# Sorted expert blocks of a two-layer AdaLN transformer: a down projection 320 columns wide that carries the LoRA down product, with the order of the block's steps rearranged

### Which function is being tuned?

```python
base_g = x @ base_gate            # (256 -> 896)
base_u = x @ base_up
for e in range(8):
    g = base_g + x @ gate_A[e] @ gate_B[e] * 0.25      # rank 64
    u = base_u + x @ up_A[e] @ up_B[e] * 0.25
    h = silu(g) * u
    oe = h @ base_down + h @ down_A[e] @ down_B[e] * 0.25   # 896 -> 256
    out = out + we[e][..., None] * oe
```

### Which lines change?

The LoRA down product and the base down product become one: `down_wide` holds for each chunk 64 columns of the block's expert (`down_A[e]`) beside the 256 base columns, copied in by ScalarE for each block (`wc`), at the left or at the right by turns; `yb` is 21 matmuls of 320 columns, and `tb` with its 14 matmuls and its reduction on VectorE is gone. ScalarE copies the 64 LoRA columns out of PSUM (`yb` part 2), and the product with `down_B` is a job of its own behind them (`db`). Block i+1 is transposed within block i's down product, the LoRA products of gate and up (`lg`, `lu`) are made two blocks ahead, and the additions of gate and up (`ag`, `au`) are apart in VectorE's order, with the weighted eviction between them. The down results alternate between banks 6 and 7. Up rows have four buffers instead of three, and GpSimd issues the gathers in another order and further ahead. `hks` is transposed in chunks 0 to 2 and 3 to 6 (`HCHUNKS`), `WIDE` is 384. To make room, `down_high` lies over `hT`, `xn` and `gate_bcast`, and the split of the base down weights waits until these are no longer used.

```diff
--- before.py
+++ after.py
@@ -57,6 +57,8 @@
 NT = B * TB
 NBLK = 2 * NT + E - 1
 ROWU = I1 + D
...
 
     def expert_blocks():
 
+        def bank(i):
+            return [6 + i % 2]
+
         def inputs(i):
             if i < NBLK:
-                job("xt", i, banks=[7])
+                job("xt", i, banks=bank(i + 1))
 
         def up(i):
             if i < NBLK:
-                job("lb", i, banks=[0, 1, 2, 3])
+                job("lg", i, banks=[0, 1])
+                job("ag", i, banks=[])
+                job("lu", i, banks=[2, 3])
+
+        def hidden(i):
+            if i < NBLK:
+                for q in range(2):
+                    job("ht", i, q, banks=[4 + q])
 
         inputs(0)
         up(0)
+        job("au", 0, banks=[])
         job("mu", 0, banks=[])
+        job("wc", 0, banks=[])
         inputs(1)
+        hidden(0)
+        job("hq", 0, banks=[])
+        up(1)
+        job("au", 1, banks=[])
         for i in range(NBLK):
-            for q in range(2):
-                job("ht", i, q, banks=[4 + q])
-            up(i + 1)
-            job("tb", i, banks=[7])
+            job("yb", i, 0, banks=bank(i))
             if i + 1 < NBLK:
                 job("mu", i + 1, banks=[])
-            job("yb", i, 0, banks=[6])
-            job("tt", i, banks=[7])
-            job("yb", i, 1, banks=[6])
             inputs(i + 2)
-            job("yb", i, 2, banks=[6])
+            if i + 1 < NBLK:
+                job("wc", i + 1, banks=[])
+            job("yb", i, 1, banks=bank(i))
+            hidden(i + 1)
+            job("yb", i, 2, banks=bank(i))
+            if i + 1 < NBLK:
+                job("hq", i + 1, banks=[])
+            if i + 2 < NBLK:
+                job("lg", i + 2, banks=[0, 1])
+            job("tt", i, banks=[4])
+            if i + 2 < NBLK:
+                job("ag", i + 2, banks=[])
+                job("lu", i + 2, banks=[2, 3])
+            job("db", i, banks=bank(i))
+            if i + 2 < NBLK:
+                job("au", i + 2, banks=[])
 
     def before_attention(i):
...
@@ -422,9 +449,12 @@
 
 
...
-        xn = sb("xn", [P, 2, TB, D], F32)
-        gate = [None, sb("gate_bcast", [P, B, D], F32)]
...
+        silu1, h_ready = sem("silu1_ready"), sem("h_ready")
         scattered = sem("scattered")
         stored = sem("stored")
         dve_step, act_step, pool_step = sem("dve_step"), sem("act_step"), sem("pool_step")
@@ -725,6 +760,10 @@
         def base_stored(eng, kind, t):
             n = base_no[kind, t]
             eng.wait_ge(brows_stored[n % 2], 16 * (n // 2 + 1))
+
+        def wide_columns(i):
+
+            return (0, 0, R1) if i % 2 == 0 else (R1, D, 0)
 
         def split_piece(n):
 
...
                                   start=n == 0, stop=n == 2 * NT - 1)
                 elif kind == "xt":
                     i, = key
+                    if i == 0:
+                        pe.wait_ge(expert_ready, 1)
+                    expert[i % 3] = nc.tensor.value_load(block_e[0:1, i:i + 1], min_val=0, max_val=E - 1)
                     pe.wait_ge(xtw_ready, i + 1)
                     for g in range(2):
                         last = nc.tensor.transpose(pb[:, g * P:(g + 1) * P], xtw[:, i % 2, g, :], small["identf"][:, :])
-                elif kind == "lb":
...
-                    expert[i % 2] = nc.tensor.value_load(block_e[0:1, i:i + 1], min_val=0, max_val=E - 1)
-                    after(pe, "xt", (i,))
-                    for g in range(2):
-                        for q in range(2):
...
-                                          start=d == 0, stop=d == 1)
+                    g = ("lg", "lu").index(kind)
+                    if g == 0:
+                        if i == 0:
+                            pe.wait_ge(wblo_ready, 2 * E)
+                        after(pe, "xt", (i,))
+                    for q in range(2):
+                        for d in range(2):
+                            last = mm(pt[:, 2 * g + q, 0:IH1], xas[:, d, g, :],
+                                      wbb[:, :, :, :].rearrange("p e g n -> p (e g n)")[
+                                          :, bass.ds(expert[i % 3] * (2 * I1) + (2 * g + q) * IH1, IH1)],
+                                      start=d == 0, stop=d == 1)
...
-                        for c in range(4 * q, min(4 * q + 4, IC1)):
-                            for d in range(2):
-                                last = mm(pb[:, 0:2 * R1].rearrange("p (w r) -> p w r", w=2),
-                                          hks[:, d, c, :], wdas[:, c, :, bass.ds(expert[i % 2] * R1, R1)],
-                                          start=c == 0 and d == 0, stop=c == IC1 - 1 and d == 1)
                 elif kind == "yb":
                     i, part = key
-                    if i == 0 and part == 0:
-                        pe.wait_ge(wdlo_ready, 1)
-                        pe.wait_ge(dblo_ready, 2)
-                    for c in (range(3), range(3, 5), range(5, IC1))[part]:
+                    lo, _, _ = wide_columns(i)
+                    if part == 0:
+                        pe.wait_ge(wide_ready, i + 1)
+                        if i == 0:
+                            pe.wait_ge(wdlo_ready, 1)
+                    if part < 2:
+                        after(pe, "ht", (i, part))
+                    for c in (range(3), range(3, IC1 - 1), range(IC1 - 1, IC1))[part]:
                         for n, (w, d) in enumerate(PARTS):
-                            last = mm(pt[:, 6, 0:D], hks[:, d, c, :], wds[:, w, c, :],
-                                             start=c == 0 and n == 0, stop=False)
-                    if part == 2:
-                        after(pe, "tt", (i,))
-                        for d in range(2):
-                            last = mm(pt[:, 6, 0:D], tks[:, d, :],
-                                      wdbs[:, :, :].rearrange("p e n -> p (e n)")[:, bass.ds(expert[i % 2] * D, D)],
-                                      start=False, stop=d == 1)
+                            last = mm(pb[:, 0:D + R1], hks[:, d, c, :], down_wide[w][:, c, lo:lo + D + R1],
+                                      start=c == 0 and n == 0, stop=c == IC1 - 1 and n == 2)
                 elif kind == "tt":
                     i, = key
-                    after(pe, "tb", (i,))
-                    last = nc.tensor.transpose(pb[:, 0:P], tsum[:, :], small["identf"][:, :])
...
+                elif kind == "db":
+                    i, = key
+                    _, _, y_at = wide_columns(i)
+                    if i == 0:
+                        pe.wait_ge(dblo_ready, 2)
+                    after(pe, "tt", (i,))
+                    for d in range(2):
+                        last = mm(pb[:, y_at:y_at + D], tks[:, d, :],
+                                  wdbs[:, :, :].rearrange("p e n -> p (e n)")[:, bass.ds(expert[i % 3] * D, D)],
+                                  start=False, stop=d == 1, skip_group_check=True)
                 last.then_inc(pe_jobs, 1)
 
...
+                elif kind == "wc":
                     i, = key
-                    act.wait_ge(g_ready, i + 1)
+                    _, t_at, _ = wide_columns(i)
+                    if i == 0:
+                        act.wait_ge(expert_ready, 1)
+                        act.wait_ge(dalo_ready, IC1)
+                        act.wait_ge(wdlo_ready, 1)
+                    if i >= 2:
+                        after_pe(act, "yb", (i - 2, 2))
+                    e = nc.scalar.value_load(block_e[0:1, i:i + 1], min_val=0, max_val=E - 1)
+                    at = t_at + (R1 if i % 2 else 0)
+                    for w in range(2):
+                        ins = nc.scalar.activation(down_wide[w][:, :, at:at + R1], wdas[:, :, w, bass.ds(e * R1, R1)], ACT.Copy)
+                    ins.then_inc(wide_ready, 1)
+                elif kind == "ag":
+                    i, = key
+                    after(act, "lg", (i,))
                     nc.scalar.activation(gu1[:, 0, :], gu1[:, 0, :], ACT.Silu).then_inc(silu1, 1)
-                elif kind == "ht":
-                    i, q = key
-                    after_pe(act, kind, key)
+                elif kind == "hq" or (kind == "ht" and key[1] == 0):
+                    i, q = key[0], int(kind == "hq")
+                    after_pe(act, "ht", (i, q))
                     if i:
-                        after_pe(act, "yb", (i - 1, 2))
-                    n = min(4, IC1 - 4 * q)
...
+                    nc.scalar.activation(hks[:, 0, HCHUNKS[q][0]:HCHUNKS[q][0] + n, :], pb[:, 0:n * P].rearrange("p (c s) -> p c s", c=n),
                                          ACT.Copy).then_inc(hhi_ready, 1)
                 elif kind == "tt":
                     i, = key
                     after_pe(act, kind, key)
                     if i:
-                        after_pe(act, "yb", (i - 1, 2))
-                    nc.scalar.activation(tks[:, 0, :], pb[:, 0:P], ACT.Copy, scale=LORA).then_inc(thi_ready, 1)
```

(98 more changed lines are left out.)

58 lines of the change are left out of this document (30 added, 28 removed).

### What does the profiler show before the change?

One profiled execution on the slowest core, in us unless ns is written; L12 is line 12 of the kernel. 1 busy time (PEld: TensorE's weight loads), 2 busy tenths in 40 slices (PEclk: granted clock), 3 DMA queues, 4 the chain that ended last, 5 costly groups with the idle time before them and its releaser, 6 DMA issues.

```text
span 757.9 us, 13060 instructions
## 1 busy us (share of the span) xinstructions
PE 681.0 (90%) x4732; PEld 585.0 (77%) x4732; DVE 524.1 (69%) x1003; ACT 320.5 (42%) x528; POOL 304.3 (40%) x352
## 2 busy tenths in 40 slices
PE   5959999979999898998999999787936999999993
PEld 2548888968888677877787888676836999999993
DVE  3778797686665775676868578595535777777772
ACT  1333543445544447437273734362731333333330
POOL 5231220015443553435133410001552777777751
PEclk9979999999999999999999999997967999999997
DMA  8452000000000000005200000566653667666652
GB/s 287 131 239 110 1 2 1 1 1 1 1 1 1 1 0 1 1 1 179 86 16 1 16 0 16 191 229 244 231 191 98 175 157 183 152 183 150 184 140 71
DMA packets 23265, 69.66 MB, mean 92 GB/s; under 512 B 3919, under 2 KB 9439, under 8 KB 22675
## 3 DMA queue, kind: packets, MB, share of 16 engines
q1 hardware_dynamic: 14002, 40.18, 15.2%
q0 software_dynamic: 9200, 28.65, 14.5%
HBM read 52.02 MB, written 17.84 MB: 92 GB/s over the span
## 4 chain that ended last, share of the span: by engine, by line
PE 37%; DVE 18%; issue 6%; DMA 3%; ACT 2%; POOL 1%; POOLq 0%; DVEq 0%; SPq 0%; ACTq 0%
PE psum L1085 5%; PE psum L1013 4%; DVE gate_up L1679 4%; DVE hidden L1689 3%; PE psum L1052 3%; PE psum L976 3%; PE psum L1093 2%; PE psum L1030 2%; PE psum L1113 2%; PE psum L903 2%; PE psum L1043 1%; PE psum L912 1%; PE psum L978 1%; PE psum L1074 1%; PE psum L964 1%
## 5 line engine op out<-in xcount | busy, mean ns | idle before, releaser
L1013 PE MATMUL psum<-hT_split,wgu_split 128*128 128x512 f32 x408 | 101.5, 398 | 1.6 <-issue 1.3
L1137 ACT ACTIVATE arena<-psum 96x1024 bf16<-96x1024 bf16 (+5 forms) x96 | 67.8, 739 | 55.7 <-PE psum L903 33.2
L1013 PEld LDWEIGHTS psum<-hT_split,wgu_split 128*128 128x128 f32 x408 | 74.8, 188 | 17.5 <-issue 2.4
L1215 ACT ACTIVATE arena<-psum 128x768 f32<-128x768 f32 x64 | 51.7, 809 | 78.7 <-PE psum L964 78.6
L976 PE MATMUL psum<-arena 128*128 128x256 f32 x256 | 78.6, 389 | 1.6 <-ACT arena L1215 1.6
L1811 POOL TENSOR_TENSOR wgu_split<-expert_weights,wgu_split 128x512 fp32r<-128x512 f32 (+1 forms) x34 | 43.7, 1287 | 89.9 <-ACT wgu_split L1251 89.9
L1113 PE MATMUL psum<-down_split,hidden_split 128*128 128x256 f32 x483 | 72.5, 291 | 0.0
L1475 DVE RECIPROCAL arena<-psum 64x256 f32<-64x256 f32 x32 | 56.3, 1759 | 15.6 <-PE psum L978 15.0
L1454 DVE TENSOR_REDUCE arena<-psum 128x2 f32<-128x512 f32 (+1 forms) x96 | 60.9, 679 | 6.1 <-PE psum L931 5.6
L1113 PEld LDWEIGHTS psum<-down_split,hidden_split 128*128 128x128 f32 x483 | 62.1, 190 | 0.0
L1030 PE MATMUL psum<-wd_split,hidden_split 128*128 128x256 f32 (+1 forms) x408 | 59.6, 296 | 1.0 <-DVE hidden_split L1574 1.0
(11 more groups left out here) (206 smaller groups left out, 1564.1 us busy)
## 6 DMA issues: line engine op xcount, KB each, us to landing
expert_weights<-in_wgu SPq DMA_DIRECT2D x1, 4224.0 KB, 12.7
lora_rows_dram<-lora_rows_out SPq DMA_DIRECT2D x8, 512.0 KB, 5.3
lora_b<-in_wb SPq DMA_DIRECT2D x8, 448.0 KB, 4.6
gate_rows_dram<-base_rows_out SPq DMA_DIRECT2D x8, 448.0 KB, 4.8
up_rows_dram<-base_rows_out SPq DMA_DIRECT2D x8, 448.0 KB, 2.9
expert_weights<-in_wmod SPq DMA_DIRECT2D x6, 512.0 KB, 7.3
expert_weights<-in_wd SPq DMA_DIRECT2D x1, 2176.0 KB, 18.5
expert_weights<-in_wbase SPq DMA_DIRECT2D x1, 1792.0 KB, 9.2
```

The source lines that it names most:

```text
L1013: last = mm(pb, wgs[:, n % 2, w, c, int(kind == "u"), :], hTs[:, d, c, :], start=t == 0, stop=t == len(terms) - 1)
L1137: nc.scalar.activation(dst, src, ACT.Copy).then_inc(done[kind], 1)
```

### How fast was the old version?

| | |
|---|---|
| median of 3 executions | 761.0 us (760.03 to 765.2) |
| the profiled execution | 759.67 us, span 757.9 us |
| busy share of the span | PE 90%, PEld 77%, DVE 69%, ACT 42%, POOL 40% |
| expert blocks: first and last matmul of `yb` (L1113) | 580.6 and 747.1 us |
| time from one block's scatter to the next (trace at 649 and 656 us) | 7.47 us |

### Faster or slower?

Faster: a run takes 1.3% less time than it did.

| | before | after |
|---|---|---|
| median of four executions, us | 760.9 (760.03 to 765.2) | 751.69 (750.33 to 753.19) |
| ratio, with its 95% interval | | 0.9866 (0.9832 to 0.9899) |
| the profiled execution, us | 759.67, span 757.9 | 753.19, span 751.4 |
| busy share: PE, PEld, DVE, ACT, POOL | 90, 77, 69, 42, 40% | 89, 75, 69, 47, 40% |

The change makes the kernel some 9 us faster. VectorE multiplies gate and up once in each block, and the starts of this product are used here as the clock of the blocks.

What follows compares the result with a forecast made beforehand. The prediction took a chain through VectorE, not TensorE's work, to bound each block at about 6.9 us. 22 intervals give back 12.5 us and the end loses about 1 us; it stated 748 us, range 740 to 757.

Steps and rivals of the forecast that it cites:

- TensorE's work: In each of the 23 expert blocks, TensorE's work falls from 7.3 to about 6.0 us.
- a chain through VectorE: Closing over two blocks, from last wide matmul by LoRA sum, ScalarE's copy, transpose, split, additions to product: 6.8 to 7.0 us.
- the end: At the kernel's end, about 1 us is lost, since the last LoRA sum comes later.
- 148 had been interpolated: In the base down product, a matmul of 320 columns takes about 148 ns; 0.45 us more for 21.
- 6.5 us of issues: In each expert block, GpSimd's issues remain as they are: the 7.47 us round less a 0.94 us wait.
- 22 intervals: Between the expert blocks, rounds of about 6.9 instead of 7.47 us give back 12.5 us in all.

### Why was the prediction right, and where it was short?

The prediction was 748 us (740 to 757) and the kernel took 751.7, from 760.9. It forecast that TensorE's work in each of the 23 blocks would fall from 7.3 to 6.0 us, that the round from block to block would nevertheless fall only from 7.47 to about 6.9 us, since a chain through VectorE would then set it, and that the end would lose 1 us.

**TensorE's work: right.** The 14 matmuls of the LoRA down product are gone, and nine wide matmuls took 1.29 us, 143 ns each (148 had been interpolated between 127 ns at 256 and 190 ns at 448 columns). A round holds 5.9 us of TensorE's work, by its timeline. With the product cut back to 256 columns and the LoRA columns multiplied in 14 matmuls of their own, in the changed order (and without the low part of `down_A`), the kernel took 764.5 us, against 761.4 before the change in the same comparison (ratio 1.002, 0.9989 to 1.0051): the gain comes from the work that the wide product takes from TensorE, not from the order alone.

**What sets the round: mostly right.** The round became 6.98 us (forecast 6.9), 1.1 us above TensorE's work. The main cause of the outcome, half a microsecond gained in each block where TensorE's work fell by 1.4, is the chain of one round: product on VectorE, transposes, splits, LoRA sum, gate addition, eviction, up addition, next product. Six of 21 wide matmuls left out (0.87 us) shortened the round by only 0.14 us, and TensorE then waited for the product. With the product made twice the round grew by 0.86 us and the kernel took 771.4 us in one execution, though VectorE had idle time; an operation of 0.42 us made twice beside the chain changed nothing (751.95 us). With the expert number read later (told below), VectorE's second low split of the hidden rows was cut from four chunks to one (0.69 to 0.29 us), which takes 0.4 us out of the chain and nothing from TensorE: the round fell by 0.17 us, from 6.83 to 6.67, and the time from 750.0 to 744.1 us; it fell no further as a second branch, by the LoRA sum, its transpose and ScalarE's copy, lies 0.2 us behind the first. The prediction had led the chain by this second branch. The one that ends last goes by the hidden rows: their transposes, ScalarE's copy and VectorE's low split (begun at 656.44 us, 0.69 us), behind which the split of the LoRA sum started at 657.05 us, though ScalarE's copy for it was done at 656.85 us.

**What the prediction didn't have: a stop of TensorE.** It put the chain alone at the round's length, 6.8 to 7.0 us. In fact the chain as such is 6.83 us, and 0.15 us more come from a path by TensorE: it stands for 0.5 to 0.7 us ahead of the transposes of the LoRA rows, where the change makes it read the block's expert number (the load alone has a median of 465 ns in its queue). With the number read where it was before the change, the stop was gone and the round 6.83 us. This path isn't TensorE's alone: of its 6.98 us, 5.9 are work, some 0.6 the stop, and 0.49 a wait for VectorE's split of the LoRA sum ahead of the down_B product. The two paths are 0.15 us apart, so taking out the stop alone brought no more than that; the low split cut short with the stop left in was not run.

**GpSimd: right in effect, by the wrong number.** The prediction had 6.5 us of issues in each round "as they are". They don't stay: the scatter went from 2.46 to 1.63 us, and the gather of the gate rows, 0.95 us before, takes 1.44. In each case the longer one is issued while VectorE's product of gate and up is running (scatter at 656.48 beside the product at 656.37 before the change, gather at 653.22 beside the product at 652.74 after it). A scatter of the kernel before that was issued ahead of the product, which started at 731.20 us, took 1.62 us like those of the kernel after:

```profile
730.06 1.62 POOL L1866 DMA_INDIRECT out_sums<-expert_out,block_target  x1 [0.17 <-issue]
```

GpSimd now waits 0.7 to 0.9 us in a round for VectorE's eviction, which leaves 6.2 us of its own, so it doesn't bound the round. The Trainium skill, "SBUF — State Buffer", section "SBUF: two separate sides", says that a VectorE operation with two inputs in SBUF and a GpSimd operation that reads SBUF want the same pair of ports, and that whichever starts first has the pair for its whole instruction. The trace fits this: the product has both inputs in SBUF, the indirect DMAs take their row numbers from SBUF tiles, the scatter grew by 0.83 us where the product had 0.97 us left to run, the gather by 0.49 where it had 0.61 left, and beside the splits and the gate addition, which read PSUM, the scatter took 1.63 us. No run moved the issue against the product by itself, so the cause isn't shown by an experiment; and with the product made twice, where a second product ran beside the rest of the gather, the gather took 1.44 us as well.

**The end: its own part right, the clock missing, which is the largest miss.** The term was 1 us, and the end behind the last product took 2.7 us more (21.9 against 19.2). One part is what was meant: the last LoRA sum is ready only behind the last wide matmul, and its copy, transpose, split and down_B product stand by themselves. Two variants whose clock stayed at 1.00 through the last block's products show its size: with the LoRA rows' low part made twice the end took 745.9 - 725.6 = 20.3 us, with the expert number read later 745.4 - 725.0 = 20.4 us, so 1.1 to 1.2 us more than before the change. The other part is TensorE's clock. The rows of busy time by stretch (us, PE, PEld, DVE, ACT, POOL, clock, DMA) of the kernel before, where it waits for the last splits, then of the kernel after, then of the variant with the low part made twice, and from the timeline of the kernel after the weight loads that begin and end three of the last wide matmuls:

```profile
740.00:745.00 5.00, 3.72 (x33) 3.49 (x32) 1.91 (x4) 0.98 (x2) 1.55 (x1) 1.00 0.26 31
```

```profile
729.00:734.00 5.00, 3.02 (x21) 2.36 (x19) 2.91 (x5) 2.43 (x6) 1.21 (x1) 1.00 0.24 26
734.00:739.00 5.00, 5.00 (x23) 4.82 (x23) 0.48 (x1) 0.00 (x0) 1.55 (x1) 0.66 0.23 26
```

```profile
725.00:730.00 5.00, 3.09 (x21) 2.43 (x19) 3.04 (x5) 2.56 (x7) 1.33 (x1) 1.00 0.25 26
730.00:735.00 5.00, 3.88 (x24) 3.46 (x24) 0.72 (x2) 0.55 (x2) 1.55 (x1) 1.00 0.23 28
```

```profile
735.47 0.33 PEld L1147 LDWEIGHTS psum<-down_wide_low,hidden_split 128*128 128x128 f32 x1
...
736.27 0.33 PEld L1147 LDWEIGHTS psum<-down_wide_low,hidden_split 128*128 128x128 f32 x1
```

Ahead of the last block's products TensorE was busy for only 3.02 of 5 us, waiting for the last splits; then the granted clock fell to a mean of 0.66, that is to the lower level of 1.2 GHz for part of the stretch, and three wide matmuls took 0.80 us (735.47 to 736.27) instead of 3 times 0.143 = 0.43. The last 21 took 4.7 us, against 21 times 0.143 = 3.0 at the full clock: about 1.7 us. The traces don't show what decides it: with the low part made twice TensorE was busy for 3.09 of 5 us at the same place and the clock stayed at 1.00, and in the variant with the low split cut short it was busy for 3.75 of 5 us and the mean clock fell to 0.66 behind it:

```profile
721.00:726.00 5.00, 3.75 (x25) 3.09 (x24) 3.09 (x6) 3.22 (x7) 1.55 (x1) 1.00 0.24 30
726.00:731.00 5.00, 4.58 (x21) 4.58 (x22) 0.77 (x3) 0.00 (x0) 1.55 (x1) 0.66 0.22 25
```

Of the changed kernel itself one execution was traced, the slowest of four.

Put together, 22 intervals gave back 11.6 us where 12.5 were forecast, and the end took 2.7 where 1 was: 8.9 us instead of 11.5. The forecast's own terms give 761.0 - 12.5 + 1 = 749.5 us; the 748 that it stated is 1.5 us below them without a reason. The median of 751.7 lies inside the range.

### What carries over to other kernels?

Where one engine is full and loses work, look for the next limit before counting the gain: add up the chain that closes from one block to the next, through every engine, and take the larger of it and of the engine's work. A matmul of few columns costs nearly as much as one of many (14 of 128 columns took 1.72 us, and 64 more columns on 21 others only 0.34, by 143 against 127 ns each), so small products with the same stationary rows are worth joining to large ones. To tell a chain from a total, double one operation in the chain, and in another run one beside it; here one cost 0.86 us in a round and the other nothing that shows.

### What did the runs show of the hardware that I had not expected?

- Reading a number from SBUF into a register of TensorE's sequencer stood in the path for 0.5 to 0.7 us behind nine matmuls, and for none behind 15 (its load took a median of 465 ns in one case and 302 in the other), nor with the read ahead of the LoRA products, behind the transposes and three matmuls.
- GpSimd's indirect DMA issues lengthened by 0.5 to 0.8 us when they were issued while VectorE's product of two SBUF tiles was running: the gather from 0.95 to 1.44 us, the scatter from 1.63 to 2.46 us.
- TensorE's clock at the end: busy for 3.02 of 5 us in the kernel after, it then went to a mean granted clock of 0.66 for the last products; in the variant with the LoRA rows' low part made twice it was busy for 3.09 of 5 us at the same place, and the clock stayed at 1.00; in the variant with VectorE's low split cut short it was busy for 3.75 of 5 us, and the clock fell to a mean of 0.66. It is worth about 1.7 us here, and may be a part of the spread between executions (750.33 to 753.19 us).
